# Key and value projections of a cross attention: one 512-column product for each tile, and another place in the order

**Trace summary.** How to read it: one execution, slowest core, us unless ns; L and a number is a source line. 1 busy time by engine, 2 the same in 40 slices (tenths; PEclk the granted TensorE clock), 3 DMA queues, 4 the chain that set the end, 5 groups by cost and what they waited for, 6 DMA issues and landing times.

```text
span 1989.0 us, 32701 instructions
## 1 busy us (share of the span) xinstructions
PE 1760.2 (88%) x12374; PEld 1139.9 (57%) x12374; DVE 1298.6 (65%) x2924; ACT 845.0 (42%) x1363; POOL 507.4 (26%) x864
## 2 busy tenths in 40 slices
PE   5999999999767879899899978997987899999977
PEld 4898888888655435455454445664454444444446
DVE  6767576766466777877878442444346677888743
ACT  2343434333331345545556712442232456666651
POOL 5443534443121020210301021441111223331200
PEclk9999999999978889999999978998898899999988
DMA  3000000010007268244363064554703157556000
GB/s 117 22 12 12 23 32 12 22 64 3 16 9 157 46 134 144 38 109 71 69 109 52 2 246 149 199 182 106 134 1 54 28 72 145 76 96 81 5 1 21
DMA packets 91397, 142.67 MB, mean 72 GB/s; under 512 B 14549, under 2 KB 59737, under 8 KB 91242
## 3 DMA queue, kind: packets, MB, share of 16 engines
q1 hardware_dynamic: 86842, 127.72, 30.5%
q10 hardware_dynamic: 2528, 7.74, 1.2%
q0 software_dynamic: 1872, 5.13, 0.7%
HBM read 109.62 MB, written 32.03 MB: 71 GB/s over the span
## 4 chain that ended last, share of the span: by engine, by line
PE 67%; DVE 19%; issue 5%; ACT 4%; POOL 2%; SPq 1%; DMA 1%; another core or an unknown queue 1%; POOLq 0%; DVEq 0%; ACTq 0%
PE bank L1220 9%; PE bank L1180 8%; PE bank L1199 7%; PE bank L1922 5%; PE bank L1527 5%; PE bank L1813 3%; PE bank L765 3%; DVE xa_part_max L1293 3%; PE bank L1815 3%; PE bank L1814 3%; PE bank L1941 3%; PE bank L2382 2%; PE bank L2367 2%; PE bank L730 1%; DVE da_neg L2501 1%
## 5 line engine op out<-in xcount | busy, mean ns | idle before, releaser
L1293 DVE TENSOR_REDUCE xa_part_max<-bank 128x1 f32<-128x448 f32 (+1 forms) x512 | 271.0, 568 | 39.9 <-PE bank L1180 37.0
L1254 ACT ACTIVATE xa_e<-bank 128x1024 f32<-128x1024 f32 (+1 forms) x208 | 212.4, 1021 | 151.9 <-PE bank L1199 150.4
L1254 ACT ACTIVATE ca_e<-bank 128x1024 f32<-128x1024 f32 (+2 forms) x208 | 196.3, 956 | 92.7 <-PE bank L1199 91.7
L1293 DVE TENSOR_REDUCE shared<-bank 128x1 f32<-128x400 f32 (+1 forms) x384 | 206.8, 570 | 39.9 <-PE bank L1180 36.3
L1180 PE MATMUL bank<-xa_kst,xa_qst 122*128 122x448 bf16 (+1 forms) x512 | 165.2, 353 | 27.8 <-DVE xa_part_max L1293 13.1
L1220 PE MATMUL bank<-xa_e,xa_vaug 128*17 128x256 f32 (+2 forms) x1792 | 142.7, 385 | 1.6 <-ACT xa_e L1254 0.6
L1220 PE MATMUL bank<-ca_e,ca_vaug 128*17 128x256 f32 (+2 forms) x1664 | 125.6, 374 | 2.0 <-ACT ca_e L1254 1.4
L1199 PE MATMUL bank<-xa_qst,xa_kst 128*128 128x256 bf16 (+1 forms) x832 | 126.8, 275 | 0.0
L1180 PE MATMUL bank<-ca_kst,ca_qst 125*128 125x400 bf16 (+2 forms) x384 | 118.2, 341 | 7.5 <-issue 3.5
L969 POOL TENSOR_TENSOR gsa_qk<-gsa_qk,gsa_rot 128x512 f32<-128x512 f32 x64 | 81.8, 1279 | 159.3 <-DVE gsa_rot L885 159.3
L1527 PE MATMUL bank<-xa_wkv,shared 128*128 128x256 f32 (+1 forms) x448 | 119.8, 397 | 2.6 <-DVE xa_part_max L1293 1.8
(11 more groups left out here) (382 smaller groups left out, 4079.9 us busy)
## 6 DMA issues: line engine op xcount, KB each, us to landing
xa_kst<-xa_k_parts SPq DMA_DIRECT2D x96, 200.1 KB, 7.9
ca_kst<-ca_k_parts SPq DMA_DIRECT2D x96, 200.1 KB, 7.9
xa_k_parts<-xa_parts SPq DMA_DIRECT2D x8, 1200.8 KB, 6.0
ca_k_parts<-moe_ctx_parts SPq DMA_DIRECT2D x8, 1200.8 KB
moe_gu<-in_expert_gate_up SPq DMA_DIRECT2D x8, 1024.0 KB
shared<-in_ctxT_split ACTq DMA_DIRECT2D x4, 1601.0 KB, 7.6
moe_ctxT<-in_ctxT SPq DMA_DIRECT2D x8, 800.5 KB, 8.3
ca_cv<-in_ctx SPq DMA_DIRECT2D x4, 1536.0 KB
```

The lines of the kernel that those rows point to most:

```text
L1254: e.activation(self.e[m % 3][0:rows, :, first:T], banks[m % 2][0:rows].rearrange("p a (h t) -> p (a h) t", t=T)[:, :, first:T], ACT.Exp, s ...
L1293: e.tensor_reduce(top, work[:, 0:hi - lo], AX.X, ALU.max).then_inc(*reduced(t, *step))
```

**Starting point.**

- median of 3 runs: 1989.56 us (1982.6 to 1990.72)
- the profiled execution: its time, its span: 1990.72 us, 1989.0 us
- PE busy: 1760.2 us, 88%
- DVE busy: 1298.6 us, 65%
- ACT busy: 845.0 us, 42%
- chain that ended last: PE 67%, DVE 19%, issue 5%, ACT 4%
- mean granted TensorE clock: 0.942
- projections of K and V, line 1527: 448 matmul records, 119.8 us busy, 397 ns mean

**Task.**

```python
q = rms_norm(x @ q_w.T + q_b, norm_q_w)
k     = rms_norm(ctx[:, :-257] @ k_w.T + k_b, norm_k_w)
k_img = rms_norm(ctx[:, -257:] @ k_img_w.T + k_img_b, norm_k_img_w)
v, v_img = ctx[:, :-257] @ v_w.T + v_b, ctx[:, -257:] @ v_img_w.T + v_img_b
out = attention(q, k, v) + attention(q, k_img, v_img)
x = x + out @ o_w.T + o_b
```

**Modification.**

`xk` and `xv` become one step `kv`: one product with a moving side of 512 columns (both halves of the weights) into a full bank, then the bias addition for K and the one for V on DVE. The values of batch 0 thereby move from the head of XA into the tail of GSA, and the fetch of the context of batch 1 with them. In XA, `kv` of batch b stands at positions 1 to 10 of the batch before it, with the next fetch right behind. For batch 1 the keys stood at 1 to 8 and the values at 23 to 36; for batches 2 and 3 the keys at -9 to -2. The k scaling and turns go to 11.5 to 21 (before: 9 to 24 for batch 1, -1 to 14 for the others), and the queries to 10.5 to 21 (before: 0 to 8, and -10 to -2).

```diff
@@ xa_early (tail of GSA)
                 if m == GSA_UNITS:
                     yield "xa_w", 2
                     for n in range(XA_TILES):
-                        yield "xk", 0, n
+                        yield "kv", 0, n
+                    yield "fetch", 1
@@ placed (GSA)
-            "q": [(on_dve, q_biased, "xa")], "xk": [(on_dve, k_biased, "xa")],
+            "q": [(on_dve, q_biased, "xa")], "kv": [(on_dve, v_biased, "xa")],
@@ xa_steps
-            def keys(b):
-                yield from (("xk", b, n) for n in range(NKT))
+            def projections(b):
+                for n in range(NKT):
+                    yield "kv", b, n
+                yield "fetch", b + 1
                 yield "k_norm", b
 
-            def values(b):
-                yield from (("xv", b, n) for n in range(NKT))
-                yield "fetch", b + 1
-
             whole_unit = XA.nk
-            first_values = spread(values(0), -30, -20)
-            parts = [first_values, list(XA.flow()), [(whole_unit, ("later", 0))]]
+            parts = [list(XA.flow()), *(spread(queries(b), (b - 1) * UNITS * whole_unit + 10.5, (b - 1) * UNITS * whole_unit + 21) for b in range(1, B)), [(whole_unit, ("later", 0))]]
             for b in range(1, B):
                 first = (b - 1) * UNITS * whole_unit
-                at = first if b == 1 else first - 10
-                parts += [spread(keys(b), at + 1, at + 8), spread(xa_keys(b), at + 9, at + 24), spread(queries(b), at, at + 8)]
-                parts += [spread(values(b), at + 23, at + 36), [(at + 27, ("load", UNITS * b))]]
+                parts += [spread(projections(b), first + 1, first + 10), spread(xa_keys(b), first + 11.5, first + 21)]
+                parts.append([(first + 27, ("load", UNITS * b))])
@@ xa_pe_step
-            elif kind in ("xk", "xv"):
+            elif kind == "kv":
                 m_, = rest
                 k0 = xa_tiles[m_][0]
-                of = slice(0, D) if kind == "xk" else slice(D, 2 * D)
                 q.wait_ge(xc_in, "xa", n)
                 q.wait_ge(xw_in, "xa")
                 for (r0, r1, s, _, _) in xa_tiles[m_][2]:
                     for c in range(DC):
-                        m = e.matmul(ps[r0:r1, 0:D], xctx[:, c, k0 + r0:k0 + r1], wkv[s][:, c, of], start=(c == 0), stop=(c == DC - 1))
-                m.then_inc(*(xk_mm if kind == "xk" else xv_mm)(n, m_))
+                        m = e.matmul(ps[r0:r1, :], xctx[:, c, k0 + r0:k0 + r1], wkv[s][:, c, :], start=(c == 0), stop=(c == DC - 1))
+                m.then_inc(*kv_mm(n, m_))
@@ xa_dve_step
                 m.then_inc(*k_biased(n, m_))
+                for (r0, r1, s, _, _) in uses:
+                    m = e.tensor_tensor(vb[r0:r1, m_, :, 0:HD], ps[r0:r1, D:2 * D].rearrange("p (h w) -> p h w", h=HEADS),
                                         bkv[s][r0:r1, D:2 * D].rearrange("p (h w) -> p h w", h=HEADS), ALU.add)
                 m.then_inc(*v_biased("xa", *step))
```

More of the change, by code:

```diff
@@ L398, in build @@
         XA_TILES = TXT // P + 1 + 2
-        XA_EARLY = ("q", "q_norm", "q_turn", "q_store", "fetch", "xk", "xv", "k_norm", "k_scale", "k_turn", "k_store", "xa_w", "xa_const", "load")
+        XA_EARLY = ("q", "q_norm", "q_turn", "q_store", "fetch", "kv", "k_norm", "k_scale", "k_turn", "k_store", "xa_w", "xa_const", "load")
         q_mm, q_biased, q_squared, q_scaled, q_ss_taken = local("gsa", "xa_q_mm"), local("gsa", "xa_q_biased"), local("gsa", "xa_q_squared"), local("gsa", "xa_q_scaled"), local("gsa", "xa_q_ss_taken")
-        xk_mm, xv_mm, k_biased, v_biased, kt_mm = local("gsa", "xa_k_mm"), local("gsa", "xa_v_mm"), local("gsa", "xa_k_biased"), local("gsa", "xa_v_biased"), local("gsa", "xa_kt_mm")
+        kv_mm, k_biased, v_biased, kt_mm = local("gsa", "xa_kv_mm"), local("gsa", "xa_k_biased"), local("gsa", "xa_v_biased"), local("gsa", "xa_kt_mm")
         k_squared, k_scaled, k_ss_taken, k_ones = local("gsa", "xa_k_squared"), local("gsa", "xa_k_scaled"), local("gsa", "xa_k_ss_taken"), local("gsa", "xa_k_ones")
@@ L1463, in build @@
         XA.q_key, XA.k_key = (lambda b: ("xa", b)), (lambda b: ("xa", b))
-        XA.v_keys = {b: (v_biased, "xa", "xv", b, NKT - 1) for b in range(B)}
+        XA.v_keys = {b: (v_biased, "xa", "kv", b, NKT - 1) for b in range(B)}
         def xa_steps():
-            def keys(b):
-                yield from (("xk", b, n) for n in range(NKT))
+            def projections(b):
+                for n in range(NKT):
+                    yield "kv", b, n
+                yield "fetch", b + 1
                 yield "k_norm", b
-            def values(b):
-                yield from (("xv", b, n) for n in range(NKT))
-                yield "fetch", b + 1
             whole_unit = XA.nk
-            first_values = spread(values(0), -30, -20)
-            parts = [first_values, list(XA.flow()), [(whole_unit, ("later", 0))]]
+            parts = [list(XA.flow()), *(spread(queries(b), (b - 1) * UNITS * whole_unit + 10.5, (b - 1) * UNITS * whole_unit + 21) for b in range(1, B)), [(whole_unit, ("later", 0))]]
             for b in range(1, B):
                 first = (b - 1) * UNITS * whole_unit
-                at = first if b == 1 else first - 10
-                parts += [spread(keys(b), at + 1, at + 8), spread(xa_keys(b), at + 9, at + 24), spread(queries(b), at, at + 8)]
-                parts += [spread(values(b), at + 23, at + 36), [(at + 27, ("load", UNITS * b))]]
+                parts += [spread(projections(b), first + 1, first + 10), spread(xa_keys(b), first + 11.5, first + 21)]
+                parts.append([(first + 27, ("load", UNITS * b))])
             for n in range(B * UNITS):
@@ L1493, in build @@
             "q": [(xa_work, q_biased)], "q_turn": [(xa_work, rest_ready), (xa_r1, part2_ready)],
-            "xk": [(xa_work, k_biased)], "xv": [(xa_work, v_biased)], "k_turn": [(xa_work, rest_ready), (xa_r1, part2_ready)],
+            "kv": [(xa_work, v_biased)], "k_turn": [(xa_work, rest_ready), (xa_r1, part2_ready)],
             "max": [(xa_work, reduced)], "neg_turn": [(xa_work, neg_turned)], "fin": [(xa_work, fin_taken)],
@@ L1559, in xa_act_step @@
                 if n:
-                    q.wait_ge(xv_mm, n - 1, NKT - 1)
+                    q.wait_ge(kv_mm, n - 1, NKT - 1)
                 e.dma_start(xctx, a["ctxT_split"][n].rearrange("(c p) k -> p c k", p=P)).then_inc(*xc_in("xa", n, by=16))
@@ L1568, in xa_act_step @@
                 e.activation(q_sq[:], qq[:, n % TB, :], ACT.Square, accum_out=q_ss[:, n % TB:n % TB + 1]).then_inc(*q_squared(n))
-            elif kind == "xk":
+            elif kind == "kv":
                 m_, = rest
@@ L1577, in xa_act_step @@
                     q.wait_ge(k_ss_taken, n - 1)
-                q.wait_ge(k_biased, "xa", *step)
+                q.wait_ge(k_biased, n, m_)
                 e.activation(k_sq[0:rows], kk[0:rows, m_, :], ACT.Square, accum_out=k_ss[0:rows, m_:m_ + 1]).then_inc(*k_squared(n, m_))
@@ L1632, in xa_dve_step @@
                 vb = XA.vaug[n % 2]
+                uses = xa_tiles[m_][2]
                 if m_ == 0:
@@ L1635, in xa_dve_step @@
                     q.wait_ge(v_const, "xa", n % 2)
+                    if n:
+                        q.wait_ge(kt_mm, "k_turn", n - 1, NKT - 1)
                     if n >= 2:
                         q.wait_ge(pv_mm, "xa", (n - 1) * UNITS - 1, "all")
-                q.wait_ge(xv_mm, n, m_)
-                for (r0, r1, s, _, _) in xa_tiles[m_][2]:
-                    m = e.tensor_tensor(vb[r0:r1, m_, :, 0:HD], ps[r0:r1, 0:D].rearrange("p (h w) -> p h w", h=HEADS),
+                q.wait_ge(kv_mm, n, m_)
+                for (r0, r1, s, _, _) in uses:
+                    m = e.tensor_tensor(kk[r0:r1, m_, :], ps[r0:r1, 0:D], bkv[s][r0:r1, 0:D], ALU.add)
+                m.then_inc(*k_biased(n, m_))
+                for (r0, r1, s, _, _) in uses:
+                    m = e.tensor_tensor(vb[r0:r1, m_, :, 0:HD], ps[r0:r1, D:2 * D].rearrange("p (h w) -> p h w", h=HEADS),
                                         bkv[s][r0:r1, D:2 * D].rearrange("p (h w) -> p h w", h=HEADS), ALU.add)
@@ L1722, in xa_sp_step @@
                 gb, db = base_views()
-                q.wait_ge(xv_mm, B - 1, NKT - 1)
+                q.wait_ge(kv_mm, B - 1, NKT - 1)
                 e.dma_start(gb, a["base_gate_up"].rearrange("(c p) n -> p c n", p=P)).then_inc(*base_in[0]("base", by=16))
```

**Predicted.** Limits alternate: the gated attention's tail waits for ACT and DVE, the cross attention is close to TensorE-bound. 1989.6 - 2 (fewer switches) - 2 (head against tail) - 5 (unit 3 wait) + 1 (pressed turns) = 1981.6 us, range 1966 to 1996.

**After the run.** The kernel now needs 0.82% more time.

The changed kernel is slower: 2005.26 us against 1990.18 us (medians of 7 runs each), a ratio of 1.0082 with a 95% interval of 1.0061 to 1.0102. The forecast was 1981.6 us.

The account below looks back on a forecast made before the run.

Parts of the forecast that it names:

- the turns pressed into fewer steps: Cross attention: turns in fewer steps, where DVE is as loaded as TensorE, charged as 1 us lost.
- strongest way to the other side: Tail takes all 14 us, ring stalls in three batches, no gain at the wait: about 2003 us; slower given 0.18.
- stalls of the ring of banks: K/V tiles: DVE, with two bias additions each beside the maxima, stalls three banks some 4 us in each of three batches.
- the tail of the gated attention: Batch 0 value products, 14 us, move here and meet 9.7 us of idle TensorE time; tail estimated to grow by 8.
- The wide product: K/V projections: 512 columns take twice as long as 256, weight loads already hidden; 2 us won for fewer switches between steps.
- The head of the cross attention: Value projections of batch 0 leave the path before the first row maxima; 10 of 14 us won, as loads still delay maxima.
- The wait of 9.7 us for the query loads of unit 3: Cross attention: about 5 us more product work between the loads queued ahead and the waiting maxima, so 5 us won.

**Why the prediction was wrong.**

**The main cause.** The change places the keys, values, turns and queries of the next batch behind the batch boundary and within 21 of 52 positions, and this order, not the width of the product, costs the time. Before, for batches 2 and 3, they were spread from position -10 to 26: the values stood at 13 to 26, behind the turns, and the load of the first unit of the batch at 17, which is at 27 now. The changed order with 256-column products took 2008.73 us (ratio 1.0117 to the kernel before); the old order with only the values of batch 0 moved took 1987.95 us (1.0008). Between the steps that bring the maxima of units 3 and 13, where both orders hold the same work, the changed order takes 329.3 us (329.4 with narrow products) and the old one 309.3, or 20.1 us less before rounding. These 20.1 us come in two parts.

The first part is the late start. The old kernel, with keys, turns, queries, values and first load of batches 2 and 3 all ten positions later and nothing merged, took 1996.77 us, a ratio of 1.0064, and 317.6 us in that stretch: 8.3 us more than before, 3.1 of idle time and 5.2 of longer busy time of TensorE. Which of the moved steps costs it was not separated.

The second part, 11.7 us, is what the changed order has on top of that, and it is all idle time of TensorE (32.3 us against 20.2). Most of it ends with a load: 10.3 us in the changed order, none in the other. Yet the keys of batch 2 are stored about as late in both, 27.3 and 28.6 us ahead of the loads for the maxima of unit 7 (45.7 us in the kernel before). The store of the keys and the last load for the first maxima of batch 2, and those maxima, in the changed kernel:

```profile
884.10 0.89 SPq L1153 DMA_DIRECT2D xa_k_parts<-xa_parts  x2
...
900.37 4.08 SPq L1134 DMA_DIRECT2D xa_qst<-xa_q_parts  x6
...
907.33 0.91 PE L1181 MATMUL bank<-xa_kst,xa_qst 122*128 122x448 bf16 x2 [3.71 <-DMA xa_qst<-xa_q_parts]
```

and in the kernel in which all of it stands ten positions later with the values still behind the turns:

```profile
883.10 0.90 SPq L1152 DMA_DIRECT2D xa_k_parts<-xa_parts  x2
...
900.57 2.87 SPq L1133 DMA_DIRECT2D xa_qst<-xa_q_parts  x6
...
908.22 0.55 PE L1180 MATMUL bank<-xa_kst,xa_qst 122*128 122x448 bf16 x2
```

There the maxima come 0.9 us later and don't wait, since from 881 to 908 us the value projections give TensorE 12.8 us of other work; in the changed kernel they were done by 841 us, so TensorE reaches the maxima early and stands still. Joining the values to the keys took away the work that covered the loads. These are two traces side by side; no run moved the values of batches 2 and 3 alone. A third piece was isolated by a run: with only the queries of batches 2 and 3 put back the stretch had 324.9 us, 4.4 less than the changed kernel. It can't be added to the two parts, since the late start moves the queries as well. The joined step itself is an unlikely cause: TensorE was busy for 39.97 of the 40 us in which the projections of batch 2 stand.

**How the order costs it.** By waits, and by the clock behind them. Between the maxima of units 3 and 13 TensorE stood idle for 32.3 us instead of 17.0, and the granted clock, which had been 1.00 from end to end, averaged 0.97. One place, in slices of 4 us of the changed kernel (PE, PEld, DVE, ACT, POOL, clock, DMA share, GB/s):

```profile
856.00:860.00 4.00, 2.07 (x17) 0.72 (x14) 3.69 (x14) 1.85 (x4) 1.28 (x2) 1.00 0.00 0
860.00:864.00 4.00, 1.95 (x11) 1.54 (x11) 3.86 (x12) 1.02 (x1) 0.46 (x1) 0.84 0.00 0
864.00:868.00 4.00, 3.47 (x25) 1.57 (x27) 3.58 (x10) 1.78 (x4) 1.35 (x4) 0.73 0.01 2
```

TensorE waits 3.86 us for DVE, which works off the small operations of the query norm, and the clock is then 0.84 and 0.73: for part of these slices the array ran at 1.2 instead of 2.4 GHz. The Trainium skill ("TensorE: Matmul & The Clock Gate", section "What's actually happening") says that the half clock is the default state and that recent activity releases it. By that the price of a wait is more than its length, and the trace agrees: idle time alone explains 15.2 of the 20.1 us, and the rest is 4.8 us of longer busy time.

**Why the waits arise.** The batch used to be a mix; now it comes in blocks that load one engine at a time. In 800 to 840 us the merged projections keep TensorE busy for 39.97 of 40 us and DVE for 23.19; in the next 40 us, the turns, it is 29.82 and 35.87. In the same two windows the kernel before has TensorE at 35.94 and DVE at 32.10, then 36.74 and 31.64:

```profile
800.00:840.00 40.00, 39.97 (x187) 16.83 (x187) 23.19 (x58) 15.11 (x35) 8.18 (x24) 1.00 0.28 34
840.00:880.00 40.00, 29.82 (x222) 14.12 (x220) 35.87 (x98) 18.55 (x34) 8.41 (x13) 0.96 0.15 52
```

(both rows are of the changed kernel). Merging is what ties the keys down: the step also writes the values of its batch into one of two buffers, which for batches 2 and 3 the products of batch 0 or 1 read up to the boundary, so the merged step can't stand at -9 as the key step alone did. That reading of the code is argued, not run. Spreading the turns over 13.5 instead of 9.5 positions, with the projections pressed into 5 positions in exchange, gained nothing (2005.19 us, ratio 1.0089), so the density of the turns alone doesn't explain the loss.

**Point by point.**

- The step that failed: the prediction charged 1 us for the turns pressed into fewer steps. What stands between the maxima of units 3 and 13 cost 20.1 us. Its strongest way to the other side named stalls of the ring of banks, 4 us for each batch, and that is the size of the waits found (3.9 us behind the query norm, up to 3.7 for the loads). But it blamed the two bias additions for each tile, and it was the query norm and the loads that stopped TensorE; the price of the clock was in neither sum. That this way ended at 2003 us, close to the 2005.26 measured, is luck in part: it charged the tail of the gated attention with 14 us, and that tail got 1.5 us shorter.
- The query norm was not in the prediction at all. Its operations on 128x2 elements take 0.16 us each but for one of 0.65, 0.2 us from start to start, and the whole of it holds DVE for 3.4 us. The Trainium skill ("VectorE: DVE Perf Modes", section "The TRN2 errata — SBUF-src ops pay a fixed extra latency per instruction") gives each DVE operation with its source in SBUF a fixed cost, and its formula for a 32-bit addition of two tensors, (N + 151)/0.96 ns, gives an estimate of 0.16 us for two elements; the trace agrees. With all queries put back to their old place these waits were gone, and another wait, for the query loads of unit 3, was back at 9.0 us; the kernel took 2005.38 us.
- The wide product was forecast to save little, 2 us, a figure with no row behind it. It saved nothing between the maxima of units 3 and 13 (329.3 against 329.4 us with narrow products), and 0.6 us from the tail of the gated attention to MoE (673.2 against 673.8). Over the whole kernel the wide form had 1.0082 and the narrow one 1.0117, with intervals that overlap a little; the rest of that gap lies in stages with the same steps.
- The tail of the gated attention was forecast to grow by 8 us. It took 119.9 us against 121.4 before, so the merged projections fitted into it. With separate steps of keys and values in the same tail it took 129.0 us, the growth that was forecast, and TensorE waited 5.9 us for two bias additions. So the joining of the two steps was worth something here, and not the width: tail and head together, up to the maxima of unit 0, took 154.1 us with separate steps, 146.6 with joined steps of narrow products and 145.2 with wide ones.
- The head of the cross attention was forecast to win 10 us and won 7.2. The first maxima waited 7.33 us for their loads there, as the prediction had expected they would.
- The wait of 9.7 us for the query loads of unit 3 was forecast to shrink by 5 us, and it is gone. But from the maxima of unit 0 to those of unit 3 it took 118.5 us, 4.2 more than before: four waits of 1.7 to 3.9 us took its place. How much of the 4.2 is the change stays open, as 118.0 us were measured in a kernel that has the steps of the kernel before up to there.
- Behind the cross attention the changed kernel was 5.1 us shorter in these two traces (824.4 against 829.4 us), which the prediction left at nothing. It is no gain of the change as far as the traces tell: two kernels with the old order from unit 3 on took 822.0 and 824.0 us there. The kernel before once waits 7.77 us for ACT in the head of MoE in its trace, the changed kernel 1.64 us at most.

**What to carry to other kernels.**

A merge of two steps into one can inherit the latest constraint of either, and what it does to the order can cost more than the product saves; ask first whether the narrow form left the array idle at all. Ask too what each step covers where it stands: independent products between the issue of a load and its first use hide the load, and moved ahead of it they hide nothing. Here the order that spread the preparation of the next batch kept two nearly full engines level, and the order in blocks paid for its waits twice, in the wait and in the clock behind it. A run that leaves work out needs the same cut in the kernel before as its control.

**What was not expected of the hardware.**

The lower clock came behind a wait of little more than 2 us. In the kernel with all the preparation of batches 2 and 3 ten positions later, a wait of 2.21 us in a slice in which TensorE was busy for 1.68 of 4 us was followed by a slice with a granted clock of 0.57. In the kernel before, at the same steps, the longest wait was 1.42 us and the clock stayed at 1.00 from 770 to 1080 us.
